# A two-layer feature-crossing kernel: the row sums of layer 0 and of layer 1 change engines

## The chip, the cores and the metric

The kernel runs on the 8 cores of one Trainium2 chip, each with an eighth of the batch and with no exchange between them. The metric is the device time of one execution in microseconds (us), taken on the slowest core; the median of three runs of the kernel before is 280.13 us (279.29 to 280.75).

## The reference, cut to what matters

The inputs are 1024 rows of 32 fields with 64 values each. Two layers form all products of a hidden vector with the fields, contract them with a weight, add a bias and take a Relu. What is given back is a sum over the 64 values: of the upper half of layer 0's output and of the whole of layer 1's.

```python
h = x0 = inputs                                    # (1024, 32, 64)
for i in range(2):
    z = einsum('bhd,bmd->bhmd', h, x0).reshape(batch, H * M, dim)
    out = relu(einsum('bcd,oc->bod', z, Ws[i]) + bs[i][None, :, None])
    if i == 0:
        h = out[:, :64, :]
        finals.append(out[:, 64:, :])
    else:
        finals.append(out)
return concatenate(finals, axis=1).sum(axis=-1)    # (1024, 192)
```

## The kernel before, in words

A core has 128 batch rows, 8192 columns of (row, value), cut into 16 chunks of 512 columns (8 rows of 64 values). A chunk c needs one item of layer 0, called (0, c, 0), and four items of layer 1, called (1, c, 0) to (1, c, 3). An item is a tile of products z with up to four columns of blocks (128 partitions by 512 each) that TensorE contracts with 128 by 128 weights. Layer 0 accumulates in the PSUM bank out0, layer 1 in the bank out1; both are used again by the next chunk. Chunk 14 of layer 1 uses out0, since layer 0 is done by then (bank1, line 204).

The order of the items is fixed by `order` (line 35) and in the steady part is: the four items of chunk c, then (0, c+3, 0), then the four of chunk c+1. Every engine walks this same list, and its own instruction order is written out by hand. Nothing reorders at run time; engines meet only through semaphores.

For most items a product is split in a rounded high part and a low rest. The stations of an item are:

- VectorE (DVE) multiplies (`products1`, line 496; `products0`, lines 474 and 479). It may run at most four items ahead of TensorE (RING, line 485).
- ScalarE (ACT) rounds z to its high part zh (`high`, line 301).
- GpSimd (POOL) subtracts to get the low part zl (line 456), item by item in list order. In the steady part this is three blocks for each layer-1 item, and one block for every second layer-0 item.
- TensorE (PE) contracts the high tiles twice (lines 623 and 624), one block in full precision (line 617), and last the low tiles (line 629), for which it waits for GpSimd. In odd chunks the fourth block of the first and the last item is split by ScalarE and VectorE instead ("in place", lines 304, 502 and 507), and the item ends with four low tiles instead of three.

After layer 0's bank is complete, ScalarE takes Relu of the lower 64 partitions into h (`relu_h`, line 315), which SP spreads by four DMAs for the next layer (line 250). Some items later it sums the upper 64 partitions (`sums0`, line 321): eight Relus of 64 columns each, written in place in the bank, each with an accumulated sum. TensorE waits for both (h_ready, sum0_ready) before it reuses out0.

After layer 1's bank is complete, ScalarE waits for the chunk's last item (group_done), takes one Relu of 128 by 512 into an SBUF tile r1 (`relu1`, line 362), and signals r1_ready, which frees the bank for TensorE (lines 639 and 646). VectorE later sums r1 by one reduction (`sums1`, line 530).

ScalarE's order in a steady chunk c is (lines 414 to 431):

```python
high((1, c, 0)); fetch(c + 3); relu1(c - 1); high((1, c, 1))
fetch_p(c + 1, 0); relu_h(c + 2); high((1, c, 2)); high((1, c, 3))
sums0(c + 2); high0(c + 3); fetch_p(c + 1, 1)
```

Here `fetch` (line 294) copies layer 0's field tile into PSUM, `fetch_p` (line 334) copies spread rows of h into PSUM, and `high0` rounds layer 0's products and copies its pair tile (lines 301 and 311).

Of the kernel before, what the change touches and what calls it, by code (L numbers as in the profile page):

```python
# [5 lines left out]
F32 = mybir.dt.float32  # L6
# [16 lines left out]
W0_PIECES = [slice(0, 1), slice(1, 3), slice(3, 5)]  # L23
W1_SPLIT = [0, 1, 2, 3]
LEAD = 3
HEAD_PLACES = [(0, 2), (1, 0), (1, 2)]


# [30 lines left out]
def build(nc, fields, spread, spread_v, picks, hpicks, w0, w1, takes, b0, b1, outT):  # L59
# [21 lines left out]
    with ExitStack() as ctx:  # L81
# [18 lines left out]
        h0_high, h0_low = pair_h[0:H, 0], pair_h[0:H, 1]  # L100
        hpicks_r = pair_l[0:H].rearrange("p (t o) -> p t o", o=P)

        h = sb("h", [H, 2, N])
        p_sb = sb("p_sb", [P, 2, 4, N])
        r1 = sb("r1", [P, N])

# [178 lines left out]
        def _(act):  # L285
# [26 lines left out]

            def relu_h(c):
                act.wait_ge(layer0_done, c + 1)
                nc.scalar.activation(h[:, c % 2], out0[0:H], ACT.Relu, bias=b0_sb[0:H]).then_inc(h_ready, 1)  # L315

            def sums0(c):

                for b in range(BPC):
                    row = out0[H:P, b * DIM:(b + 1) * DIM]  # L320
                    last = nc.scalar.activation(row, row, ACT.Relu, bias=b0_sb[H:P], accum_out=sum0[H:P, c * BPC + b:c * BPC + b + 1])  # L321
                last.then_inc(sum0_ready, 1)

            def fetch_p(c, half):
                some = slice(2 * half, 2 * half + 2)
# [26 lines left out]

            def round_h0():
                act.wait_ge(h_ready, 1)
                nc.scalar.activation(h0_high, h[:, 0], ACT.Copy).then_inc(h0_high_ready, 1)

            def relu1(c):
                act.wait_ge(group_done, turn[1, c, GROUPS - 1] + 1)
                if c > 0:

                    act.wait_ge(sum1_ready, c)
                nc.scalar.activation(r1[:], bank1(c), ACT.Relu, bias=b1_sb[:]).then_inc(r1_ready, 1)  # L362

            def high_w1(i):
                some = slice(4 * i, 4 * i + 4)
# [7 lines left out]
            round_h0()  # L373
            act.wait_ge(w0f_ready, 3)
            nc.scalar.activation(w0h[:], w0f[:], ACT.Copy).then_inc(w0h_ready, 1)
            sums0(0)
            high_w1(0)
            high_w1(1)
            high_w1(2)
# [1 line left out]
            high_w1(3)  # L381
            relu_h(1)
            high((1, 0, 3))
            sums0(1)
            fetch_p(1, 0)
            fetch_p(1, 1)
            relu1(0)
            high((1, 1, 0))
            relu_h(2)
            fetch(3)  # L390
            high((1, 1, 1))
            sums0(2)
            high0(3)
            high((1, 1, 2))
            fetch(4)
            high((1, 1, 3))
            fetch_p(2, 0)
            relu_h(3)
            sums0(3)
            high0(4)  # L400
            fetch_p(2, 1)
            high((1, 2, 0))
            relu1(1)
            high((1, 2, 1))
            fetch(5)
            relu_h(4)
            high((1, 2, 2))
            fetch_p(3, 0)
            high((1, 2, 3))
            sums0(4)  # L410
            high0(5)
            fetch_p(3, 1)

            for c in range(3, CHUNKS):
                high((1, c, 0))
                if c + 3 < CHUNKS:
                    fetch(c + 3)
                relu1(c - 1)
                high((1, c, 1))
                if c + 1 < CHUNKS:  # L420
                    fetch_p(c + 1, 0)
                if c + 2 < CHUNKS:
                    relu_h(c + 2)
                high((1, c, 2))
                high((1, c, 3))
                if c + 2 < CHUNKS:
                    sums0(c + 2)
                if c + 3 < CHUNKS:
                    high0(c + 3)
                if c + 1 < CHUNKS:  # L430
                    fetch_p(c + 1, 1)
            relu1(CHUNKS - 1)

        @block.gpsimd
        def _(pool):
# [23 lines left out]
        def _(dve):  # L459
# [9 lines left out]
            def products0(c):  # L469
                item = (0, c, 0)  # L470
                dve.wait_ge(qv_loaded[fields_of(c)], qv_count(c))
                dve.wait_ge(au_ready, c - HEAD + 1)
                dve.wait_ge(group_done, turn[item] - RING + 1)
                nc.vector.tensor_tensor(z[:, slot(item), 0:3], au_ps[:, 0].unsqueeze(1).to_broadcast([P, 3, N]), qv[:, fields_of(c), 0:3], ALU.mult).then_inc(z_ready, 1)  # L474
                if c > LEAD:
                    sums1(c - LEAD - 1)

                dve.wait_ge(z_ready, turn[item] + 1)
                nc.vector.tensor_tensor(au_ps[:], au_ps[:], qv[:, fields_of(c), 3:5], ALU.mult).then_inc(pair_ready, 1)  # L479
# [44 lines left out]
                dve.wait_ge(w0l_ready, 2)  # L524
                nc.vector.scalar_tensor_tensor(wuv[:], w0h[:, 4].bitcast(F32), takes_sb[:, 0:1], wuv_low[:], ALU.mult, ALU.add).then_inc(w0l_ready, 1)

            def sums1(c):

                dve.wait_ge(r1_ready, c + 1)
                nc.vector.tensor_reduce(sum1[:, c * BPC:(c + 1) * BPC], r1[:].rearrange("p (b d) -> p b d", d=DIM), AX_X, ALU.add).then_inc(sum1_ready, 1)  # L530

            nc.vector.memset(r1[:], 0.0).then_inc(zeros_ready, 1)
            dve.wait_ge(picks_loaded, 16)
# [10 lines left out]
            nc.vector.tensor_tensor(head_pairs[0], au_ps[0:PAIRS, 1], au[0:PAIRS, 0, 1], ALU.mult).then_inc(head_pairs_ready, 1)  # L544

            dve.wait_ge(h0_high_ready, 1)
            nc.vector.tensor_tensor(h0_low, h[:, 0], h0_high.bitcast(F32), ALU.subtract).then_inc(h0_low_ready, 1)
            for n, (layer, c, i) in enumerate(ORDER[1:], 1):
                if layer == 0 and c < HEAD:
                    dve.wait_ge(au_loaded[fields_of(c)], au_count(c))  # L550
                    dve.wait_ge(qv_loaded[fields_of(c)], qv_count(c))
                    if turn[layer, c, i] >= RING:
                        dve.wait_ge(group_done, turn[layer, c, i] - RING + 1)
                    head_products(c, slice(0, 4)).then_inc(z_ready, 1)
                    head_pair_products(c)
                elif layer == 0:
                    products0(c)
                else:
                    products1(c, i)
                lows_of(ORDER[n - 1])  # L560
                if (layer, c, i) == (1, 0, 1):
                    pair_weights()
                if in_place[layer, c, i]:
                    place_products((layer, c, i))
                if (layer, i) == (1, GROUPS - 1) and c + LEAD >= CHUNKS:
                    sums1(c - 1)
            lows_of(ORDER[-1])
            sums1(CHUNKS - 1)

        @block.tensor  # L570
        def _(pe):
# [20 lines left out]
            def head_contract(c):  # L592
                item = (0, c, 0)
                if c > 0:

                    pe.wait_ge(h_ready, c)
                    pe.wait_ge(sum0_ready, c)
                    pe.wait_ge(z_ready, turn[item] + 1)
                for j in range(4):
                    if c == 0:  # L600
                        if j in (0, 1, 3):
                            pe.wait_ge(w0f_ready, (j + 1) // 2 + 1)
                        if j < 3:
                            pe.wait_ge(q0_used, j + 1)
                        else:
                            pe.wait_ge(z_ready, 1)
                    last = nc.tensor.matmul(out0[:], w0f[:, j], z[:, slot(item), j], start=j == 0, stop=False)  # L607
                last.then_inc(group_done, 1)
                pe.wait_ge(head_pairs_ready, c + 1)
                nc.tensor.matmul(out0[:], w0f[0:PAIRS, 4], head_pairs[c], start=False, stop=True).then_inc(layer0_done, 1)  # L610
# [21 lines left out]
            def contract1(c, i):  # L632
                item = (1, c, i)
                if i == 0 and c == 0:

                    pe.wait_ge(a0_copied, 1)
                elif i == 0 and c < CHUNKS - 2:

                    pe.wait_ge(r1_ready, c)
                elif i == 0 and c == CHUNKS - 2:  # L640

                    pe.wait_ge(h_ready, CHUNKS)
                    pe.wait_ge(sum0_ready, CHUNKS)
                elif i == 0 and c == CHUNKS - 1:

                    pe.wait_ge(r1_ready, c - 1)
                wf, wh, wl = ([w[:, 4 * i + j] for j in range(4)] for w in (w1f, w1h, w1l))
                out, n, placed = bank1(c), pool_lows[item], [3] * in_place[item]
                if item == (1, 0, 0):
                    pe.wait_ge(first_group_half_ready, 1)  # L650
                if n:
                    pe.wait_ge(zh_ready, pool_count[item])
                    high_tiles(out, item, range(n), wh, wl, i == 0)
                last = float_tiles(out, item, range(n, 4 - len(placed)), wf, i == 0, i == GROUPS - 1 and not n and not placed)
                if placed:
                    pe.wait_ge(place_high_ready, place_count[item])
                    high_tiles(out, item, placed, wh, wl, False)
                if n:
                    pe.wait_ge(zl_pool_ready, pool_count[item])
                    last = low_tiles(out, item, range(n), wh, i == GROUPS - 1 and not placed)  # L660
                if placed:
                    pe.wait_ge(place_low_ready, place_count[item])
                    last = low_tiles(out, item, placed, wh, i == GROUPS - 1)
                last.then_inc(group_done, 1)

            def contract0(c):
                item = (0, c, 0)

                pe.wait_ge(h_ready, c)
                pe.wait_ge(sum0_ready, c)  # L670
                wf, wh, wl = ([w[:, t] for t in range(4)] for w in (w0f, w0h, w0l))
                n = pool_lows[item]
                if n:
# [88 lines left out]
```

## Time and profile before

| what | value |
|---|---|
| median of three runs | 280.13 us |
| the profiled execution, its own time | 278.86 us |
| its span, slowest core (first to last instruction) | 277.1 us |
| spans of the eight cores | 273.8 to 277.1 us |
| mean granted TensorE clock of the eight cores | 0.973 to 0.988 of full speed |
| instructions | 2868 |

The span leaves 1.8 us of the execution outside it. Times in the rows below count from the span's start. A line number (L301) is that of the kernel before. "PEld" is the weight load that precedes a matmul; "idle before" is what an engine waited for just ahead of an instruction.

### The profile page before, as it was taken

What the parts mean: (1) busy time and instruction counts of PE and PEld (TensorE: products, weight loads), DVE (VectorE), ACT (ScalarE), POOL (GpSimd) and SP (SyncE); (2) the same over time, 40 slices, a digit from 0 to 9 for tenths busy, and PEclk for the clock granted to TensorE, in tenths of its full rate; (3) what the DMA queues carried; (4) which work ended last, traced back from release to release, by engine and by line L of the source; (5) the groups of instructions that cost most, each with busy time, mean ns of one, the idle gap of its engine ahead of it and who ended that gap; (6) DMA issues with size and microseconds to landing.
All of it is one profiled execution on the core that took longest, in us unless ns stands there. A gap on an engine that the chain in (4) does not pass through costs nothing.

```text
span 277.1 us, 2868 instructions; the slowest of 8 cores (273.8 to 277.1 us)
## 1 busy us (share of the span) xinstructions
PE 262.1 (95%) x897; PEld 170.9 (62%) x897; DVE 235.0 (85%) x190; ACT 225.0 (81%) x446; POOL 229.2 (83%) x85
## 2 busy tenths in 40 slices
PE   6969949998899999999999999999999999999994
PEld 2524425555565767677666767677767766876763
DVE  2429944596999999999999999999999999999770
ACT  2452374769999999999999999999999999898460
POOL 4225293556898999999999999999999999998993
PEclk9997997999999999999999999999999999999999
DMA  4899579875899797877797979879795853250000
GB/s 111 226 240 226 129 156 221 202 217 129 191 255 238 177 205 185 189 205 185 198 183 206 182 202 170 246 156 218 175 187 128 183 124 85 48 108 2 0 0 9
DMA packets 16631, 45.02 MB, mean 162 GB/s; under 512 B 1992, under 2 KB 2312, under 8 KB 14696
## 3 DMA queue, kind: packets, MB, share of 16 engines
q1 hardware_dynamic: 16360, 44.47, 68.8%
q0 software_dynamic: 176, 0.13, 0.3%
q10 hardware_dynamic: 80, 0.23, 0.3%
q8 instruction: 7, 0.11, 0.2%
q14 instruction: 8, 0.07, 0.1%
HBM read 29.00 MB, written 0.10 MB: 105 GB/s over the span
## 4 chain that ended last, share of the span: by engine, by line
PE 70%; DVE 10%; POOL 8%; ACT 7%; issue 2%; DMA 1%; SPq 0%; DVEq 0%; ACTq 0%
PE out L617 19%; PE out L629 15%; PE out L623 14%; PE out L624 14%; POOL zl L456 6%; DVE z L496 5%; PE out L607 3%; ACT zh L301 2%; ACT out L321 2%; DMA p_sb<-fields 1%; POOL w1l L449 1%; PE out L685 1%; PE out L679 1%; PE out L686 1%; PE out L678 1%
## 5 line engine op out<-in xcount | busy, mean ns | idle before, releaser
L456 POOL TENSOR_TENSOR zl<-z,zh 128x1536 fp32r<-128x1536 f32 (+2 forms) x69 | 216.1, 3162 | 19.9 <-ACT zh L301 19.0
L496 DVE TENSOR_TENSOR z<-p_ps,qv 128x2048 f32<-128x2048 f32 (+1 forms) x63 | 131.0, 2103 | 3.6 <-ACT p_ps L334 3.6
L301 ACT ACTIVATE zh<-z 128x1536 fp32r<-128x1536 f32 (+2 forms) x69 | 92.3, 1345 | 16.3 <-DVE z L496 16.0
L623 PE MATMUL out<-zh,w1h 128*128 128x512 f32 x197 | 79.7, 405 | 0.9 <-ACT r L362 0.9
L624 PE MATMUL out<-zh,w1l 128*128 128x512 f32 x197 | 77.8, 395 | 0.0
L629 PE MATMUL out<-zl,w1h 128*128 128x512 f32 x197 | 71.1, 472 | 5.3 <-POOL zl L456 5.2
L617 PE MATMUL out<-z,w1f 128*128 128x512 f32 x118 | 60.2, 611 | 0.0
L629 PEld LDWEIGHTS out<-zl,w1h 128*128 128x128 f32 x197 | 36.5, 189 | 32.8 <-issue 16.4
L623 PEld LDWEIGHTS out<-zh,w1h 128*128 128x128 f32 x197 | 37.3, 189 | 12.1 <-issue 2.5
L624 PEld LDWEIGHTS out<-zh,w1l 128*128 128x128 f32 x197 | 37.3, 189 | 9.2 <-issue 1.0
L321 ACT ACTIVATE out<-out,b_sb 64x64 f32<-64x64 f32 x128 | 35.0, 274 | 0.4
L334 ACT ACTIVATE p_ps<-p_sb 128x1024 f32<-128x1024 f32 x30 | 30.6, 1021 | 2.5 <-DMA p_sb<-h 1.6
L474 DVE TENSOR_TENSOR z<-au_ps,qv 128x1536 f32<-128x1536 f32 x13 | 22.8, 1756 | 11.5 <-ACT au_ps L294 7.0
L617 PEld LDWEIGHTS out<-z,w1f 128*128 128x128 f32 x118 | 23.1, 196 | 11.5 <-issue 7.6
L617 PE MATMUL out<-z,w0f 128*128 128x512 f32 x60 | 27.7, 592 | 0.0
L321 ACT ACTIVATION_READ_ACCUMULATOR out<-out,b_sb 64x1 f32 x128 | 25.2, 197 | 0.2
L362 ACT ACTIVATE r<-out,b_sb 128x512 f32<-128x512 f32 x16 | 10.9, 681 | 12.0 <-PE out L629 12.0
L315 ACT ACTIVATE h<-out,b_sb 64x512 f32<-64x512 f32 x16 | 10.8, 677 | 10.5 <-PE out L610 8.8
L617 PEld LDWEIGHTS out<-z,w0f 128*128 128x128 f32 x60 | 11.3, 189 | 9.8 <-issue 8.9
L507 DVE TENSOR_TENSOR zl<-p_ps,zh 128x512 fp32r<-128x512 f32 x21 | 14.3, 683 | 2.8 <-ACT zh L304 2.8
L479 DVE TENSOR_TENSOR au_ps<-au_ps,qv 128x1024 f32<-128x1024 f32 x13 | 15.9, 1224 | 0.0
L530 DVE TENSOR_REDUCE sum<-r 128x8 f32<-128x512 f32 x16 | 10.8, 677 | 4.8 <-ACT r L362 4.8
(70 smaller groups left out, 199.3 us busy)
## 6 DMA issues: line engine op xcount, KB each, us to landing
qv<-fields SPq DMA_DIRECT2D x15, 1024.0 KB, 10.3
p_sb<-h SPq DMA_DIRECT2D x60, 256.0 KB, 4.5
au<-spread SPq DMA_DIRECT2D x13, 512.0 KB, 5.4
qv<-spread_v SPq DMA_DIRECT2D x13, 256.0 KB, 9.6
w1f<-w SPq DMA_DIRECT2D x4, 256.0 KB, 10.5
p_sb<-w SPq DMA_DIRECT2D x2, 256.0 KB, 7.9
au<-spread SPq DMA_DIRECT2D x2, 256.0 KB
p_sb<-picks ACTq DMA_DIRECT2D x1, 224.0 KB, 3.8
```

Source lines behind the costliest of these rows:

```text
L301: nc.scalar.activation(zh[:, slot(item), some], z[:, slot(item), some], ACT.Copy).then_inc(zh_ready, 1)
L321: last = nc.scalar.activation(row, row, ACT.Relu, bias=b0_sb[H:P], accum_out=sum0[H:P, c * BPC + b:c * BPC + b + 1])
L334: nc.scalar.activation(p_ps[:, some], p_sb[:, c % 2, some], ACT.Copy).then_inc(p_ready, 1)
L456: nc.gpsimd.tensor_tensor(zl[:, slot(item), some], z[:, slot(item), some], zh[:, slot(item), some].bitcast(F32), ALU.subtract).then_inc(zl ...
L474: nc.vector.tensor_tensor(z[:, slot(item), 0:3], au_ps[:, 0].unsqueeze(1).to_broadcast([P, 3, N]), qv[:, fields_of(c), 0:3], ALU.mult).the ...
L479: nc.vector.tensor_tensor(au_ps[:], au_ps[:], qv[:, fields_of(c), 3:5], ALU.mult).then_inc(pair_ready, 1)
L496: nc.vector.tensor_tensor(z[:, slot(item), 0:n], p.unsqueeze(1).to_broadcast([P, n, N]), q[:, 0:n], ALU.mult).then_inc(z_ready, 1)
L507: nc.vector.tensor_tensor(zl[:, slot(item), 3], p_ps[:, item[2]], zh[:, slot(item), 3].bitcast(F32), ALU.subtract).then_inc(place_low_read ...
L617: last = nc.tensor.matmul(out, w[j], z[:, slot(item), j], start=opens and j == 0, stop=closes and j == tiles[-1])
L623: nc.tensor.matmul(out, wh[j], zh[:, slot(item), j], start=opens and j == 0, stop=False)
L624: nc.tensor.matmul(out, wl[j], zh[:, slot(item), j], start=False, stop=False)
L629: last = nc.tensor.matmul(out, wh[j], zl[:, slot(item), j], start=False, stop=closes and j == tiles[-1])
```

## The change

Layer 1's sums go to ScalarE: for every chunk but the last, `relu1` is replaced by `sums1`, eight Relus of 128 partitions by 64 columns, in place in the chunk's PSUM bank, each with an accumulated sum. They stand where relu1 stood, and only the last of the eight signals sum1_ready, for which TensorE now waits before it reuses the bank. The last chunk keeps the one Relu into r1 and VectorE's reduction.

Layer 0's sums go to VectorE: h gets 128 partitions, relu_h covers all of them in one instruction, and one VectorE reduction over h's upper 64 partitions (`sums0`) takes the place of the eight Relus, which leave ScalarE's order. relu_h waits until the sums of two chunks earlier are done with its half of h. TensorE waits only for h_ready.

```diff
-        h = sb("h", [H, 2, N])
+        h = sb("h", [P, 2, N])
...
             def relu_h(c):
                 act.wait_ge(layer0_done, c + 1)
-                nc.scalar.activation(h[:, c % 2], out0[0:H], ACT.Relu, bias=b0_sb[0:H]).then_inc(h_ready, 1)
-            def sums0(c):
-                for b in range(BPC):
-                    row = out0[H:P, b * DIM:(b + 1) * DIM]
-                    last = nc.scalar.activation(row, row, ACT.Relu, bias=b0_sb[H:P], accum_out=sum0[H:P, c * BPC + b:c * BPC + b + 1])
-                last.then_inc(sum0_ready, 1)
+                if c > 1:
+                    act.wait_ge(sum0_ready, c - 1)
+                nc.scalar.activation(h[:, c % 2], out0[:], ACT.Relu, bias=b0_sb[:]).then_inc(h_ready, 1)
...
-            def relu1(c):
+            def sums1(c):
                 act.wait_ge(group_done, turn[1, c, GROUPS - 1] + 1)
-                if c > 0:
-                    act.wait_ge(sum1_ready, c)
-                nc.scalar.activation(r1[:], bank1(c), ACT.Relu, bias=b1_sb[:]).then_inc(r1_ready, 1)
+                for b in range(BPC):
+                    row = bank1(c)[:, b * DIM:(b + 1) * DIM]
+                    last = nc.scalar.activation(row, row, ACT.Relu, bias=b1_sb[:], accum_out=sum1[:, c * BPC + b:c * BPC + b + 1])
+                last.then_inc(sum1_ready, 1)
...
                 high((1, c, 0))
                 if c + 3 < CHUNKS:
                     fetch(c + 3)
-                relu1(c - 1)
+                sums1(c - 1)
                 high((1, c, 1))
...
                 high((1, c, 3))
-                if c + 2 < CHUNKS:
-                    sums0(c + 2)
                 if c + 3 < CHUNKS:
                     high0(c + 3)
...
-                if c > LEAD:
-                    sums1(c - LEAD - 1)
+                if c == HEAD + 2:
+                    sums0(c - 2)
+                if c >= HEAD + 2:
+                    sums0(c - 1)
...
-            def sums1(c):
-                dve.wait_ge(r1_ready, c + 1)
-                nc.vector.tensor_reduce(sum1[:, c * BPC:(c + 1) * BPC], r1[:].rearrange("p (b d) -> p b d", d=DIM), AX_X, ALU.add).then_inc(sum1_ready, 1)
+            def sums0(c):
+                dve.wait_ge(h_ready, c + 1)
+                nc.vector.tensor_reduce(sum0[H:P, c * BPC:(c + 1) * BPC], h[H:P, c % 2].rearrange("p (b d) -> p b d", d=DIM), AX_X, ALU.add).then_inc(sum0_ready, 1)
...
                     pe.wait_ge(h_ready, c)
-                    pe.wait_ge(sum0_ready, c)
...
                 elif i == 0 and c < CHUNKS - 2:
-                    pe.wait_ge(r1_ready, c)
+                    pe.wait_ge(sum1_ready, c)
```

The eight Relus of layer 0 leave the hand-written opening of ScalarE's order in the same way, and relu1(0) and relu1(1) there become sums1(0) and sums1(1). VectorE's first three reductions of layer 0 stand after the items (1, 0, 2), (1, 1, 0) and (1, 1, 3), and its last one after (1, 13, 3).

## Rows read from the trace of the kernel before

**Rows 1.** The page, busy time (share of the span) and instructions by engine
```profile
PE 262.1 (95%) x897; PEld 170.9 (62%) x897; DVE 235.0 (85%) x190; ACT 225.0 (81%) x446; POOL 229.2 (83%) x85
```
**Rows 2.** Busy time by stretch: PE, PEld, DVE, ACT, POOL, TensorE clock, DMA share, GB/s
```profile
160.00:175.00 15.00, 15.00 (x57) 10.25 (x56) 14.37 (x11) 14.18 (x29) 14.74 (x5) 1.00 0.82 187
```
**Rows 3.** The chain that ended last, in order of time: start us, us, what
```profile
63.78 0.28 ACT out L321
...
85.59 13.92 POOL zl L456 x4
99.56 1.20 PE out L629 x4
...
219.73 0.91 PE out L629 x4
```
**Rows 4.** Timeline of TensorE's weight loads at five ends of items
```profile
84.51 0.53 PEld L629 LDWEIGHTS out<-zl,w1h 128*128 128x128 f32 x3 [1.09 <-POOL zl L456]
85.08 0.41 PEld L617 LDWEIGHTS out<-z,w0f 128*128 128x128 f32 x2
...
100.36 0.19 PEld L623 LDWEIGHTS out<-zh,w0h 128*128 128x128 f32 x1
...
160.31 0.19 PEld L623 LDWEIGHTS out<-zh,w0h 128*128 128x128 f32 x1
...
163.64 0.19 PEld L623 LDWEIGHTS out<-zh,w1h 128*128 128x128 f32 x1
...
261.69 0.19 PEld L623 LDWEIGHTS out<-zh,w1h 128*128 128x128 f32 x1
```
**Rows 5.** Timeline of ACT, the Relus of chunks 14 and 15
```profile
262.12 0.69 ACT L362 ACTIVATE r<-out,b_sb 128x512 f32<-128x512 f32 x1 [2.87 <-PE out L629]
...
273.63 0.69 ACT L362 ACTIVATE r<-out,b_sb 128x512 f32<-128x512 f32 x1 [4.83 <-PE out L629]
```
**Rows 6.** Timeline of ACT, sums0(10), then chunk 8: start us, us, line
```profile
168.09 0.28 ACT L321 ACTIVATE out<-out,b_sb 64x64 f32<-64x64 f32 x1
...
170.65 1.03 ACT L311 ACTIVATE pair_h<-au_ps 128x1024 fp32r<-128x1024 f32 x1
...
175.85 0.69 ACT L362 ACTIVATE r<-out,b_sb 128x512 f32<-128x512 f32 x1
176.53 1.49 ACT L301 ACTIVATE zh<-z 128x1536 fp32r<-128x1536 f32 x1
```
**Rows 7.** Timeline of POOL, the five items from (1, 8, 0) on
```profile
160.09 17.60 POOL L456 TENSOR_TENSOR zl<-z,zh 128x1536 fp32r<-128x1536 f32 x5 [0.27 <-ACT zh L301]
178.09 11.72 POOL L456 TENSOR_TENSOR zl<-z,zh 128x1536 fp32r<-128x1536 f32 x4 [0.40 <-ACT zh L301]
```
**Rows 8.** Groups of instructions by line and form: busy us, mean ns of one, idle before
```profile
L456 POOL TENSOR_TENSOR zl<-z,zh 128x1536 fp32r<-128x1536 f32 x56 | 195.4, 3515 | 16.1 <-ACT zh L301 15.3
...
L321 ACT ACTIVATE out<-out,b_sb 64x64 f32<-64x64 f32 x128 | 35.0, 274 | 0.4
...
L321 ACT ACTIVATION_READ_ACCUMULATOR out<-out,b_sb 64x1 f32 x128 | 25.2, 197 | 0.2
...
L362 ACT ACTIVATE r<-out,b_sb 128x512 f32<-128x512 f32 x16 | 10.9, 681 | 12.0 <-PE out L629 12.0
...
L530 DVE TENSOR_REDUCE sum<-r 128x8 f32<-128x512 f32 x16 | 10.8, 677 | 4.8 <-ACT r L362 4.8
```
**Rows 9.** DMA issues: out, engine, count, KB each, us to landing
```profile
qv<-fields SPq DMA_DIRECT2D x15, 1024.0 KB, 10.3
p_sb<-h SPq DMA_DIRECT2D x60, 256.0 KB, 4.5
```
**Rows 10.** Timeline of POOL in the last chunks
```profile
220.06 28.08 POOL L456 TENSOR_TENSOR zl<-z,zh 128x1536 fp32r<-128x1536 f32 x9 [0.28 <-ACT zh L301]
...
251.91 12.94 POOL L456 TENSOR_TENSOR zl<-z,zh 128x1024 fp32r<-128x1024 f32 x5 [1.03 <-ACT zh L301]
265.27 6.95 POOL L456 TENSOR_TENSOR zl<-z,zh 128x1536 fp32r<-128x1536 f32 x2 [0.41 <-ACT zh L301]
```

More of the change, by code:

```diff
@@ L25 @@
 LEAD = 3
+SUMS0_AT = [(1, 0, 2), (1, 1, 0), (1, 1, 3)]
 HEAD_PLACES = [(0, 2), (1, 0), (1, 2)]
@@ L354, in round_h0 @@
                 act.wait_ge(h_ready, 1)
-                nc.scalar.activation(h0_high, h[:, 0], ACT.Copy).then_inc(h0_high_ready, 1)
-            def relu1(c):
+                nc.scalar.activation(h0_high, h[0:H, 0], ACT.Copy).then_inc(h0_high_ready, 1)
+            def sums1(c):
                 act.wait_ge(group_done, turn[1, c, GROUPS - 1] + 1)
-                if c > 0:
-                    act.wait_ge(sum1_ready, c)
-                nc.scalar.activation(r1[:], bank1(c), ACT.Relu, bias=b1_sb[:]).then_inc(r1_ready, 1)
+                for b in range(BPC):
+                    row = bank1(c)[:, b * DIM:(b + 1) * DIM]
+                    last = nc.scalar.activation(row, row, ACT.Relu, bias=b1_sb[:], accum_out=sum1[:, c * BPC + b:c * BPC + b + 1])
+                last.then_inc(sum1_ready, 1)
             def high_w1(i):
@@ L375, in _ @@
             nc.scalar.activation(w0h[:], w0f[:], ACT.Copy).then_inc(w0h_ready, 1)
-            sums0(0)
             high_w1(0)
@@ L383, in _ @@
             high((1, 0, 3))
-            sums0(1)
             fetch_p(1, 0)
             fetch_p(1, 1)
-            relu1(0)
+            sums1(0)
             high((1, 1, 0))
@@ L391, in _ @@
             high((1, 1, 1))
-            sums0(2)
             high0(3)
@@ L398, in _ @@
             relu_h(3)
-            sums0(3)
             high0(4)
@@ L402, in _ @@
             high((1, 2, 0))
-            relu1(1)
+            sums1(1)
             high((1, 2, 1))
@@ L409, in _ @@
             high((1, 2, 3))
-            sums0(4)
             high0(5)
@@ L431, in _ @@
                     fetch_p(c + 1, 1)
-            relu1(CHUNKS - 1)
+            act.wait_ge(group_done, turn[1, CHUNKS - 1, GROUPS - 1] + 1)
+            nc.scalar.activation(r1[:], bank1(CHUNKS - 1), ACT.Relu, bias=b1_sb[:]).then_inc(r1_ready, 1)
         @block.gpsimd
@@ L546, in _ @@
             dve.wait_ge(h0_high_ready, 1)
-            nc.vector.tensor_tensor(h0_low, h[:, 0], h0_high.bitcast(F32), ALU.subtract).then_inc(h0_low_ready, 1)
+            nc.vector.tensor_tensor(h0_low, h[0:H, 0], h0_high.bitcast(F32), ALU.subtract).then_inc(h0_low_ready, 1)
             for n, (layer, c, i) in enumerate(ORDER[1:], 1):
@@ L564, in _ @@
                     place_products((layer, c, i))
-                if (layer, i) == (1, GROUPS - 1) and c + LEAD >= CHUNKS:
-                    sums1(c - 1)
+                if (layer, c, i) in SUMS0_AT:
+                    sums0(SUMS0_AT.index((layer, c, i)))
+                if (layer, c, i) == (1, CHUNKS - LEAD, GROUPS - 1):
+                    sums0(CHUNKS - 1)
             lows_of(ORDER[-1])
-            sums1(CHUNKS - 1)
+            dve.wait_ge(r1_ready, 1)
+            nc.vector.tensor_reduce(sum1[:, BATCH - BPC:BATCH], r1[:].rearrange("p (b d) -> p b d", d=DIM), AX_X, ALU.add).then_inc(sum1_ready, 1)
         @block.tensor
@@ L637, in contract1 @@
                 elif i == 0 and c < CHUNKS - 2:
-                    pe.wait_ge(r1_ready, c)
+                    pe.wait_ge(sum1_ready, c)
                 elif i == 0 and c == CHUNKS - 2:
                     pe.wait_ge(h_ready, CHUNKS)
-                    pe.wait_ge(sum0_ready, CHUNKS)
                 elif i == 0 and c == CHUNKS - 1:
-                    pe.wait_ge(r1_ready, c - 1)
+                    pe.wait_ge(sum1_ready, c - 1)
                 wf, wh, wl = ([w[:, 4 * i + j] for j in range(4)] for w in (w1f, w1h, w1l))
@@ L669, in contract0 @@
                 pe.wait_ge(h_ready, c)
-                pe.wait_ge(sum0_ready, c)
                 wf, wh, wl = ([w[:, t] for t in range(4)] for w in (w0f, w0h, w0l))
```

## The prediction
> **What bounds the kernel now.** I read the busy table first, then one stretch of the steady part, the chain of waits, and last the timelines of ScalarE, GpSimd and TensorE around the end of a chunk's layer 1. The table [rows 1] shows four engines between 81% and 95%, so a share alone settles nothing. In the steady stretch [rows 2] TensorE works 15.00 of 15.00 us at full clock, and GpSimd 14.74: TensorE bounds, and GpSimd is close behind. The chain says the same in order of time [rows 3]: it runs through GpSimd up to 99.51 us (85.59 + 13.92) and from 99.56 us through TensorE. The reader is to see two equal points there, the last low tiles of (1, 3, 3), which end at 100.76, and of (1, 11, 3), which end at 220.64: eight chunks in 119.88 us, **14.985 us a chunk**.
>
> What the change touches is a loop. Call T(c) the moment when ScalarE finds chunk c's layer-1 bank complete. From T(c) ScalarE takes the Relu, then rounds (1, c+1, 1). Only then can GpSimd subtract (1, c+1, 1), and in its fixed order (1, c+1, 2) and (1, c+1, 3). TensorE ends the chunk with the low tiles of that last item, which is T(c+1). The links, each from a row:
>
> - GpSimd's end to T: TensorE starts 0.05 us after it [rows 3]; three low tiles last 0.57 us (84.51 to 85.08), four 0.80 (99.56 to 100.36) until the next item's weights [rows 4]; ScalarE starts 0.43 us after that (261.69 to 262.12 [rows 4, 5]). Together 1.05 or 1.28.
> - The Relu: the next instruction starts 0.68 us later (175.85 to 176.53 [rows 6]).
> - The rounding until GpSimd starts: 1.56 us (176.53 to 178.09 [rows 6, 7]).
> - Three GpSimd items of 3.515 us [rows 8]: 10.55 us. The run of five in 17.60 us [rows 7] gives 3.52 each.
>
> The loop is 13.84 us into an even chunk and 14.07 into an odd one, mean **13.96**. It has 1.03 us of room under TensorE's 14.985, which is why no wait shows today.
>
> **The change part by part.** Layer 1's eight Relus take the Relu's place in this loop. The nearest rows are the eight of layer 0 now, same columns, on 64 partitions: from the first to the next ScalarE instruction 2.56 us (168.09 to 170.65 [rows 6]), the reads of the accumulator overlapping the next Relu. Bounds: 0.68 us if eight cost no more than the one Relu, and 3.77 us if every Relu and every read were serial (8 times 274 plus 197 ns [rows 8]). I take 2.56, as engine, columns and place in PSUM are the same and the Relu of 128 partitions by 512 shows no surcharge in its 681 ns. That is 1.88 us more on the loop: 15.72 into an even chunk, 15.95 into an odd one, mean **15.83**, now above TensorE's 14.985. Each pass then costs 0.85 us more, and the wait moves to TensorE's low tiles of the last item (line 629), for GpSimd.
>
> The rows show an ACTIVATE of 64 columns at 274 ns, and eight with their reads at 2.56 us. The Trainium skill, "ScalarE: Activation LUTs", section "What ACT_TABLE_LOAD costs", gives 280 ns plus 0.833 ns a column with a pointer bias, and 93 ns of overlap between neighbours. By that eight would take an estimated 2.02 us, and the sum would be about 6 us smaller, some 284 us; these rows include the accumulator's reads, so the sum stays with them.
>
> Layer 0's eight Relus leave ScalarE. They stood late in the chunk, before high0, and ScalarE is not what the loop waits for there: after the rounding of (1, c+1, 1) it has 10.55 us of GpSimd cover for the rest of its list. So 2.56 us a chunk off ScalarE gives nothing in the steady part. It does remove work ahead of the field copy (fetch) and the rounding of (1, c+1, 0), so that ScalarE stands ready at T. relu_h on 128 partitions has the form of the old Relu, 681 ns: nothing.
>
> VectorE gives up sixteen reductions of 677 ns [rows 8] and gets sixteen plus the last one: 0.68 us in all, hidden, as its busy time is 14.37 of 15 us [rows 2] and the pass gets longer. Its new wait for h_ready is for a relu_h that stands two roundings back in ScalarE's order; behind it queue the pair products and, through them, high0. relu_h's new wait is for a reduction two chunks old: nothing. TensorE loses its waits on sum0_ready; in the steady part the chain runs through no wait of it, so I cost that at nothing. Its new wait for the bank comes after layer 0's item, which takes 3.33 us (160.31 to 163.64 [rows 4]) and begins 0.43 us ahead of T, so the bank is wanted at T + 2.90 and free at T + 2.6: covered by 0.3 us.
>
> What ScalarE does after the sums starts 1.88 us later within a pass: fetch_p, relu_h and with it SP's four spreads, and behind these in SP's queue the next field load. The spreads land in 4.5 us and are read about a pass later; the fields land in 10.3 us [rows 9] and are used about 13 us after issue in the longer pass. Both stay covered, the second by some 2 us.
>
> **The opening.** One set of layer 0's Relus stands on the chain at 63.78 us [rows 3] and another soon after; 5.12 us go and twice 1.88 come in (chunks 1 and 2), so T(2) comes up to 1.36 us earlier. From there the loop already bounds: T(2) to T(3) took 15.28 us (85.08 + 0.43 to 100.36 + 0.43 [rows 4]) and needs 15.95, leaving 0.69; ScalarE's field copy ahead of sums1(2) may eat the rest. I take -0.4 for T(3), with -1.4 and 0 as ends.
>
> **The sum.** Eight passes from T(3) to T(11) give 8 times 0.85, **6.8 us**; with the opening, 6.4. Into chunk 12 both kernels need about the same, since (1, 12, 3) has one GpSimd block. But GpSimd's unbroken run of nine items, 220.06 to 248.14 [rows 10], starts its second item at 223.58, 2.9 us after T(11), and afterwards at T(11) + 2.56 + 1.56, 1.2 us later. So (1, 13, 3) leaves GpSimd at 248.14 + 6.4 + 1.2 = 255.7 and T(13) is 257.0. Next pass: 2.56, a rounding of two blocks (1.1, an estimate from 1.56 for three), seven GpSimd blocks at 12.94 / 11 us [rows 10], 8.2, and 1.05: T(14) is 269.9, against 262.12 [rows 5], **+7.8**. Last pass: 1.9 us more ahead of GpSimd's final two items, which end at 272.22 [rows 10], 0.1 us before they hold up TensorE: the last Relu moves from 273.63 [rows 5] by 7.8 + 1.9 - 0.1, **+9.6 us**. The profiled execution took 278.86 us, 1.27 under the median of the three runs; 9.6 more is 288.5 beside it, and **289.7 us** beside the median of 280.13.
>
> **The rivals.** 0.5% (1.4 us) is about what a measurement of this kernel can tell from no change.
>
> *No change, 280.1 us.* TensorE works 15.00 of 15.00 us, its instructions stay the same, and if the loop kept inside its 1.03 us of room, a chunk would still take 14.985 us. For it: no row shows this loop waiting. Against it: it needs 1.88 where 1.03 is free, and GpSimd idles only 0.27 and 0.40 us before a rounding [rows 7]. It decides if a pass stays at or under 14.99. The Trainium skill, "Perfetto Trace Analysis", section "Identifying the Most-Contended Engine", names the engine of the highest occupancy as the bottleneck; here that is TensorE at 95%, and by that rule this would be the outcome. Chance 0.08.
>
> *Faster, 277.0 us.* The eight Relus on the other bank would have to come in under 0.68 + 1.03 = 1.71 us, 0.21 each. Then no pass grows, and the opening keeps 5.12 less twice 1.03, 3.1 us. For it: both sets on the opening's chain do go. Against it: the spacing is 0.29 us and more [rows 6]. Chance 0.09.
>
> *Much slower, about 303 us.* On 128 partitions the reads do not overlap: 3.77 us instead of 2.56, 1.21 more in each of the eleven passes that count above (eight, and those ahead of chunks 13, 14 and 15), 13.3 us on top. TensorE would then also wait at the bank. Against it: the rows of 64 partitions. Chance 0.05.
>
> **How the numbers follow.** My forecast, the loop at about 15.8 us, has 0.78. Its own range: if the reads were free, eight take 2.19 us (8 times 274 ns), 0.37 less in eleven passes, 4.1, and with the full gain in the opening another 1.0: 284.6. At the other end a spacing a quarter wider adds 0.56 in eleven passes, 6.2: 295.9. To hold 8 in 10 I let the range reach down to no change: 280.0 to 296.0. Faster 0.09, within 0.5% 0.08, slower 0.83.
>
> **What would show it.** Right: TensorE's equal points lie 15.7 to 16.0 us apart; GpSimd idles over 1 us a chunk before line 456's (1, c+1, 1), released by the rounding; TensorE waits at the low tiles of a chunk's last item; ScalarE's sums start on TensorE's end and span about 2.56 us. VectorE's wait for TensorE before layer 0's products grows. Wrong: passes of 14.99 us, or GpSimd without new idle time; a TensorE wait at the first item of a chunk, released by the sums, would mean that the bank and not the loop decides; a wait of VectorE on fields, that the later loads were not covered.

## The result, and the profile after

The changed kernel takes 289.26 us (median of four runs, 287.44 to 289.33) where the kernel before takes 279.71: **a ratio of 1.032, with a 95% interval from 1.027 to 1.038**. The profiled execution took 289.32 us with a span of 287.5 us, on core 7; the cores span 283.5 to 287.5 us. The forecast was 289.7, slower. Medians and ratios in this text leave out slow executions, which are over 1.5% above the kernel's fastest, most of them with a lower granted clock on one die.

The busy table of the page, which answers to [rows 1]:

```profile
PE 264.8 (92%) x897; PEld 169.4 (59%) x897; DVE 242.1 (84%) x191; ACT 208.3 (72%) x415; POOL 228.9 (80%) x85
```

TensorE and GpSimd do the same work as before, in the same number of instructions. ScalarE lost 16.7 us of work, more than any engine gained, and the kernel became slower.

The waits between 85 and 245 us (total us, times, longest):

```profile
POOL zl L447 <- ACT zh L302: 15.5, 11, 3.5
...
PEld out L624 <- POOL zl L447: 12.0, 18, 1.1
DVE z L465 <- PE out L624: 7.8, 10, 1.4
...
PEld out L618 <- ACT out L358: 4.1, 2, 3.8
```

GpSimd waits for ScalarE's rounding, TensorE's low tiles wait for GpSimd, and VectorE waits for TensorE. The first two rows are links of the prediction's loop; the third is the wait of VectorE that it named as a sign. In the kernel before, the same three waits are short, from 85 to 235 us:

```profile
DVE z L474 <- PE out L629: 4.5, 9, 0.6
POOL zl L456 <- ACT zh L301: 3.4, 8, 1.1
...
PEld out L629 <- POOL zl L456: 1.1, 3, 0.6
```

The last row of the changed kernel is TensorE's wait for the bank: two times in the whole stretch, once for 3.8 us in the opening, so the bank is not what sets a chunk's length.

One pass of the loop, from T(4) to T(5). ScalarE first: the sums of chunk 4 and the rounding behind them, then the sums of chunk 5.

```profile
119.20 0.29 ACT L358 ACTIVATE out<-out,b_sb 128x64 f32<-128x64 f32 x1 [0.39 <-PE out L624]
...
121.25 0.32 ACT L358 ACTIVATE out<-out,b_sb 128x64 f32<-128x64 f32 x1
...
121.54 1.52 ACT L302 ACTIVATE zh<-z 128x1536 fp32r<-128x1536 f32 x1
...
134.88 0.29 ACT L358 ACTIVATE out<-out,b_sb 128x64 f32<-128x64 f32 x1
```

GpSimd in the same stretch, whose idle time answers to [rows 7]:

```profile
107.73 13.85 POOL L447 TENSOR_TENSOR zl<-z,zh 128x1536 fp32r<-128x1536 f32 x4 [1.28 <-ACT zh L302]
123.14 15.16 POOL L447 TENSOR_TENSOR zl<-z,zh 128x1536 fp32r<-128x1536 f32 x5 [1.56 <-ACT zh L302]
138.81 13.84 POOL L447 TENSOR_TENSOR zl<-z,zh 128x1536 fp32r<-128x1536 f32 x4 [0.51 <-ACT zh L302]
```

And the chain that ended last, in order of time, which answers to [rows 3]:

```profile
123.14 10.46 POOL zl L447 x3
133.64 1.20 PE out L624 x4
...
141.25 1.76 DVE z L465
...
149.35 1.02 ACT au_ps L295
150.38 0.84 ACT out L358 x6
...
154.23 10.46 POOL zl L447 x3
164.73 1.20 PE out L624 x4
...
226.97 1.20 PE out L624 x4
```

The reader is to see how the pass adds up. The sums start at 119.20 with ScalarE waiting for TensorE (the 0.39). They hold the rounding to 121.54, 2.34 us. GpSimd starts at 123.14 after idling 1.56 us, needs 10.46 for its three items, and TensorE's low tiles start 0.04 us after that. T(5) is 134.88, a pass of 15.68 us. From the end of (1, 5, 3) at 134.84 to that of (1, 11, 3) at 228.17 are six chunks in 93.33 us, **15.555 us a chunk** against 14.985 before (14.95 by the marks below). The chain now alternates: into odd chunks it goes through the sums and GpSimd all the way. On the way to T(6) it comes from VectorE's layer-0 products over ScalarE's field copy, which ends just when the sums could start (150.38). Both branches are equal to 0.1 us there, so the prediction's "ScalarE stands ready at T" holds with nothing to spare.

For the rest of the text I use four marks in each core's timeline of ScalarE: the start of its first Relu on the finished layer-1 bank of chunks 0, 3, 11 and 15. The table has the median over the eight cores of the profiled execution, in us.

| kernel | T(0) | T(0) to T(3) | T(3) to T(11) | T(11) to T(15) |
|---|---|---|---|---|
| before | 44.6 | 55.7 | 119.6 | 52.7 |
| the change | 43.3 | 59.0 | 124.4 | 55.9 |
| e1, both sums on VectorE | 43.1 | 57.6 | 121.6 | 52.2 |
| e2, four Relus of 128 | 43.3 | 56.4 | 120.7 | 53.2 |
| e3b, twelve Relus | 42.4 | 60.2 | 133.8 | 60.4 |
| e4, fields first | 43.3 | 55.6 | 124.4 | 55.9 |
| e5, rounding first | 44.1 | 63.4 | 139.3 | 56.3 |
| e6, opening only | 43.1 | 55.6 | 119.4 | 52.7 |
| e7, first two sums | 42.9 | 55.7 | 119.6 | 52.7 |

T(0) differs by some 3 us between cores of one run (42.4 to 45.7 before, 41.4 to 44.6 after). The steady stretch and the last chunks agree on all cores to 0.1 us in both kernels. By these marks the change costs 3.3 us in the opening after T(0), 4.8 in the steady part and 3.2 in the last chunks, and T(0) itself lies 1.3 us earlier.

The opening. The first rows are VectorE's timeline of the changed kernel, then a weight load of TensorE.

```profile
77.73 1.76 DVE L465 TENSOR_TENSOR z<-au_ps,qv 128x1536 f32<-128x1536 f32 x1 [2.76 <-DMA qv<-spread_v]
79.52 1.28 DVE L523 TENSOR_REDUCE sum<-h 64x8 f32<-64x512 f32 x2
80.83 1.23 DVE L472 TENSOR_TENSOR au_ps<-au_ps,qv 128x1024 f32<-128x1024 f32 x1
...
89.90 0.19 PEld L618 LDWEIGHTS out<-zh,w1h 128*128 128x128 f32 x1 [3.81 <-ACT out L358]
```

VectorE came early to chunk 5's products and waited 2.76 us for the fields. Then two reductions stood ahead of the pair product, where one had stood before. The products behind that pair and ScalarE's field copy (86.43 to 87.45) stand ahead of the sums of chunk 2 on the chain that ended last, so these came late, and TensorE waited 3.81 us for the bank. On all eight cores VectorE waits here, 1.6 to 3.3 us. In the kernel before, the same products start without a wait at nearly the same time:

```profile
77.89 1.76 DVE L474 TENSOR_TENSOR z<-au_ps,qv 128x1536 f32<-128x1536 f32 x1
```

The last piece of this load lands at 77.87 us there, 0.02 us ahead of its use (0.02 to 1.0 on the eight cores). It was hidden to within a hair before, and the products that use it could come only that much earlier.

### The profile page after: what moved, and what is told of

Same layout as the page of the kernel before. It is cut to its first block, busy times and chain, and to the rows that moved or that the text cites. A ratio compares the mean times of both kernels' runs of the same rounds, so it can differ in the third digit from the quotient of the medians.

```text
span 287.5 us, 2837 instructions; the slowest of 8 cores (283.5 to 287.5 us)
## 1 busy us (share of the span) xinstructions
PE 264.8 (92%) x897; PEld 169.4 (59%) x897; DVE 242.1 (84%) x191; ACT 208.3 (72%) x415; POOL 228.9 (80%) x85
## 4 chain that ended last, share of the span: by engine, by line
POOL 24%; PE 23%; ACT 17%; DVE 14%; DMA 9%; SPq 6%; issue 4%; POOLq 1%; DVEq 0%; ACTq 0%
POOL zl L447 24%; ACT out L358 7%; PE out L624 7%; PE out L612 6%; ACT zh L302 6%; DMA qv<-fields 5%; DVE z L489 5%; PE out L618 4%; DVE z L465 4%; DMA qv<-spread_v 4%; PE out L619 4%; DVE au_ps L472 2%; ACT au_ps L295 2%; POOLq L82 1%; PE out L602 1%
## 5 line engine op out<-in xcount | busy, mean ns | idle before, releaser
L302 ACT ACTIVATE zh<-z 128x1536 fp32r<-128x1536 f32 (+2 forms) x69 | 93.5, 1377 | 15.1 <-DVE z L489 14.2
L618 PE MATMUL out<-zh,w1h 128*128 128x512 f32 x197 | 80.7, 410 | 5.0 <-ACT out L358 4.5
L624 PE MATMUL out<-zl,w1h 128*128 128x512 f32 x197 | 69.1, 462 | 9.4 <-POOL zl L447 8.9
L358 ACT ACTIVATE out<-out,b_sb 128x64 f32<-128x64 f32 x120 | 34.9, 298 | 7.6 <-PE out L624 7.1
L312 ACT ACTIVATE pair_h<-au_ps 128x1024 fp32r<-128x1024 f32 x13 | 13.3, 1026 | 21.0 <-DVE au_ps L472 21.0
L358 ACT ACTIVATION_READ_ACCUMULATOR out<-out,b_sb 128x1 f32 x120 | 26.1, 217 | 0.0
L305 ACT ACTIVATE zh<-p_ps 128x512 fp32r<-128x512 f32 x21 | 12.9, 615 | 3.4 <-DVE p_ps L495 3.4
L319 ACT ACTIVATE h<-out,b_sb 128x512 f32<-128x512 f32 x16 | 11.4, 714 | 4.7 <-PE out L605 4.7
```

The source lines that it names most:

```text
L302: nc.scalar.activation(zh[:, slot(item), some], z[:, slot(item), some], ACT.Copy).then_inc(zh_ready, 1)
L358: last = nc.scalar.activation(row, row, ACT.Relu, bias=b1_sb[:], accum_out=sum1[:, c * BPC + b:c * BPC + b + 1])
L618: nc.tensor.matmul(out, wh[j], zh[:, slot(item), j], start=opens and j == 0, stop=False)
L624: last = nc.tensor.matmul(out, wh[j], zl[:, slot(item), j], start=False, stop=closes and j == tiles[-1])
```

## The experiments

My theory: the eight Relus stand between T and the rounding of the next chunk's second item, on a loop through GpSimd whose room was 1 us. The rivals: VectorE's reductions of layer 0 cost the time, or TensorE's wait for the bank does. For the opening: chunk 5's fields hold it.

**e1, one half of the change.** Layer 0 stays on VectorE, layer 1 returns to one Relu and a reduction there.

```diff
 def sums1(c):
     act.wait_ge(group_done, turn[1, c, GROUPS - 1] + 1)
-    for b in range(BPC):
-        row = bank1(c)[:, b * DIM:(b + 1) * DIM]
-        last = nc.scalar.activation(row, row, ACT.Relu, bias=b1_sb[:], accum_out=sum1[:, c * BPC + b:c * BPC + b + 1])
-    last.then_inc(sum1_ready, 1)
+    if c > 0:
+        act.wait_ge(sum1_ready, c)
+    nc.scalar.activation(r1[:], bank1(c), ACT.Relu, bias=b1_sb[:]).then_inc(r1_ready, 1)
```

> Layer 0's half of the change alone: its sums stay on VectorE, layer 1 goes back to one Relu of 128 by 512 on ScalarE and a reduction on VectorE. Loop theory (the sums between the bank's end and the next rounding cost the time): the loop falls from 15.55 to about 13.9 us, passes from chunk 3 to 11 return to 14.95 to 15.1 us (VectorE's 14.4 us per chunk grows by 0.6 and may just bind), the time is 278.5 to 281. Rival (moving layer 0's sums to VectorE costs the time): the time stays at 287 to 290.

Measured: 281.75 us, ratio 1.007 (1.003 to 1.011). Most of the loss is gone: the steady part falls from 124.4 to 121.6 us, the last chunks from 55.9 to 52.2. It does not fall to 119.6. The busy time of 30 us of the steady part (PE, PEld, DVE, ACT, POOL, clock, DMA share, GB/s) shows why:

```profile
145.00:175.00 30.00, 29.83 (x111) 20.46 (x110) 29.75 (x24) 23.01 (x24) 28.79 (x10) 1.00 0.82 193
```

VectorE works 29.75 of 30 us, and the chain that ended last stays on VectorE from 105 to 200 us. With both reductions it has become the bound, at 15.2 us a chunk. I had named that as possible; the time is 0.75 us above the range I gave. So VectorE's reductions do cost 0.25 us a chunk here, where it keeps layer 1's sums as well. In the change itself VectorE waits for TensorE instead; e2 tests the rival there.

**e2, a smaller dose.** Four Relus of 128 columns; half of the sums are left out.

```diff
-    for b in range(BPC):
-        row = bank1(c)[:, b * DIM:(b + 1) * DIM]
+    for b in range(0, BPC, 2):
+        row = bank1(c)[:, b * DIM:(b + 2) * DIM]
```

> The changed kernel with four Relus of 128 columns instead of eight of 64 per chunk of layer 1, so half of layer 1's sums are left out and the others cover two rows. Estimated length of the four: 1.4 us instead of 2.34. Loop theory: 15.55 - 0.95 = 14.6 us, under TensorE's 14.985, so passes return to about 14.97 us, GpSimd is no longer waited for, and of the 9.6 us some 4.6 of the steady part and 2.5 of the last chunks go: 281.5 to 284. Rival (the sums cost nothing in the steady part, VectorE's reductions do): 288 to 290.

Measured: 281.07 us, ratio 1.004 (1.001 to 1.007), 0.4 us under the range. ScalarE's timeline gives the four at 1.36 us:

```profile
148.53 0.33 ACT L358 ACTIVATE out<-out,b_sb 128x128 f32<-128x128 f32 x1
...
149.55 0.35 ACT L358 ACTIVATE out<-out,b_sb 128x128 f32<-128x128 f32 x1
149.89 1.50 ACT L302 ACTIVATE zh<-z 128x1536 fp32r<-128x1536 f32 x1
```

The busy time of TensorE over the same 30 us is full again (29.41 us in the change):

```profile
145.00:175.00 30.00, 30.00 (x112) 20.63 (x112) 29.18 (x22) 24.45 (x38) 28.92 (x10) 1.00 0.79 193
```

VectorE's reductions and TensorE's wait on sum1_ready are as in the change; only the length of the sums differs, by 0.98 us. It takes 3.7 us from the steady part and 2.7 from the last chunks. What VectorE's reductions can still cost here is the rest to the kernel before: 120.7 against 119.6 us in the steady part, some 0.1 us a chunk.

**e3b, a larger dose.** Four more Relus ahead of the eight.

```diff
+    for b in range(4):
+        nc.scalar.activation(r1[:, b * DIM:(b + 1) * DIM], bank1(c)[:, b * DIM:(b + 1) * DIM], ACT.Relu, bias=b1_sb[:], accum_out=spare[:, 4 * c + b:4 * c + b + 1])
     for b in range(BPC):
```

> The changed kernel with twelve Relus instead of eight per chunk of layer 1: four more, with sums, ahead of the eight, into spare tiles; about 1.16 us more. Loop theory: every pass grows by 1.16 us to 16.7, so T(3) to T(11) takes 133.7 us, and the time grows by eleven times 1.16 to about 302. Rival (TensorE's wait for the bank sets the pass): the bank is free at T + 3.5 and wanted at T + 2.9, a pass of 15.6 us, T(3) to T(11) unchanged at 124 to 125, 289 to 292.

Measured: 304.77 us in a single run. T(3) to T(11) takes 133.8 us, 16.72 a chunk, where 133.7 was expected. ScalarE's timeline gives the twelve at 3.48 us:

```profile
138.81 0.32 ACT L358 ACTIVATE r<-out,b_sb 128x64 f32<-128x64 f32 x1 [0.75 <-PE out L627]
...
142.29 1.55 ACT L303 ACTIVATE zh<-z 128x1536 fp32r<-128x1536 f32 x1
```

The waits between 100 and 235 us:

```profile
PEld out L627 <- POOL zl L450: 19.0, 23, 1.1
...
PEld out L621 <- ACT out L361: 6.5, 8, 1.2
```

TensorE does wait for the bank now, once a chunk, 0.8 us on average. A bank that set the pace would have given 124 to 125 us. From 117 to 201 us the chain that ended last goes over the sums, the rounding, three GpSimd items and the low tiles in every chunk and never over this wait, so it lies in a gap that GpSimd leaves anyway.

**e4, the field load of the opening.** One exchange in SP's order.

```diff
+    if c == 1:
+        load_qv(c + 4)
     spread_h(c + 2)
-    if c + 4 < CHUNKS:
+    if 1 < c and c + 4 < CHUNKS:
         load_qv(c + 4)
```

> The changed kernel with one exchange in SP's order: chunk 5's field loads are issued ahead of the spreads of chunk 3, 3 us earlier. Theory of the opening (VectorE waits 2.8 us for these fields at 77.7 us, and that takes back what the opening gained): T(2) and T(3) come 2 to 2.8 us earlier and the end with them: 286.5 to 287.5. Rival (the opening is held by ScalarE or the bank anyway, or GpSimd's order absorbs it): 289.

Measured: 286.15 us, ratio 1.023 (1.017 to 1.028), 3.1 us less than the change. T(0) to T(3) falls from 59.0 to 55.6 us, and every later stretch stays the same to 0.1 us. VectorE's products for chunk 5 now follow without a wait, on all eight cores:

```profile
75.82 1.75 DVE L467 TENSOR_TENSOR z<-au_ps,qv 128x1536 f32<-128x1536 f32 x1
```

So with this load early the opening's loss is gone, although the sums are as long as in the change and the double reduction still stands ahead of the pair. The load alone doesn't make the loss either: e2 leaves it in its place, VectorE waits 0.8 to 2.5 us for it, and with its short sums T(0) to T(3) is 56.4 us. The 3.4 us come of the late load and the long sums together.

**e5, the rounding ahead of the sums.** The obvious repair of the loop.

```diff
-    sums1(c - 1)
     high((1, c, 1))
+    sums1(c - 1)
```

> The changed kernel with the rounding of (1, c, 1) ahead of the sums of chunk c-1 in ScalarE's order, for chunks 3 to 15. The loop through GpSimd then loses the 2.34 us of the sums, but the bank comes free 1.5 us or more later, at about T + 4, where TensorE wants it at T + 2.9. Bank theory: TensorE now waits at the first item of every chunk, some 1.1 us or more, passes of 16.1 us or more, 291 to 297. If the bank did not matter, passes would return to 14.97 us and the time to about 284.

Measured: 310.98 us in a single run, far over my range. TensorE's weight loads at the first items of two chunks, and VectorE's wait between 100 and 235 us:

```profile
144.89 0.19 PEld L618 LDWEIGHTS out<-zh,w1h 128*128 128x128 f32 x1 [2.88 <-ACT out L358]
...
161.96 0.19 PEld L618 LDWEIGHTS out<-zh,w1h 128*128 128x128 f32 x1 [1.98 <-ACT out L358]
```

```profile
DVE z L465 <- PE out L624: 18.8, 7, 4.4
```

The bank theory holds here, as expected for this order: TensorE waits 2 to 3 us a chunk for the sums. The size was off, since I counted the bank alone. VectorE may run only four items ahead, so a late TensorE makes its products late, and the rounding that now stands ahead of the sums waits for those. Sums, bank, products and rounding form a second loop, 17.4 us a chunk (139.3 / 8); from 130 to 200 us the chain that ended last goes round it and never through GpSimd. Neither of the two places tried for ScalarE's sums is cheap.

**e6, a version that is to beat both.** Layer 0's sums of chunks 0 to 4 alone are reduced on VectorE, with e4's exchange, and the reductions of chunks 3 and 4 stand behind the pair product instead of ahead of it; all other sums stay as in the kernel before.

```diff
+    rows = P if c < EARLY else H          # EARLY = 5
+    nc.scalar.activation(h[0:rows, c % 2], out0[0:rows], ACT.Relu, bias=b0_sb[0:rows]).then_inc(h_ready, 1)
...
+    if c + 2 < CHUNKS:
+        late_sums0(c + 2)                 # the eight Relus of before
```

> A version that is to beat both: VectorE reduces layer 0's sums of chunks 0 to 4 only, from the wide h; from chunk 5 on layer 0 is summed on ScalarE and layer 1 on VectorE as in the kernel before; chunk 5's field loads go ahead of chunk 3's spreads. Loop theory: passes and the last chunks as before (119.6 and 52.7 us), and the opening up to T(3) takes 53 to 54.5 us where it took 55.6 before: 277.5 to 279, ratio 0.992 to 0.998. Rival (something else holds the opening, the spreads for example): 280, ratio 1.

Measured: 277.71 us against 279.35, ratio **0.993 (0.990 to 0.997)**, 0.7% faster than the kernel before. The gain is not where I expected it. T(0) to T(3) takes 55.6 us, as before; T(0) lies 1.5 us earlier, and the steady part is 0.2 us shorter. The chain that ended last runs through VectorE from 58.65 to 88.08 us, with three of the moved reductions on it:

```profile
61.57 0.68 DVE sum L534
...
80.75 1.28 DVE sum L534 x2
```

So some of what ScalarE gives up in the opening comes back on VectorE; how much was not tried. The profiled execution took 279.48 us, among the longest of this kernel, so its stretches can be read but not its gain. e7 asked whether the gain lies ahead of T(0).

**e7, the first two sums alone.** The kernel before, with only chunks 0 and 1 of layer 0 reduced on VectorE (EARLY = 2) and SP's order unchanged.

> The kernel before with only the layer-0 sums of chunks 0 and 1 moved from ScalarE to VectorE reductions; no other order is changed. In e6 the times after T(0) equal those of before, and T(0) lay 1.5 us earlier, so the theory is that e6's gain comes from ScalarE's opening ahead of T(0), where the eight Relus of chunk 0 stand ahead of the rounding of layer 1's weights. Theory: T(0) about 1.3 us earlier than in the kernel before, the rest as before, 277.5 to 278.6, ratio 0.992 to 0.997. Rival (the gain of e6 lies in chunks 2 to 4, or T(0) is chance of the loads): 279.7, ratio 1.

Measured: 278.25 us against 279.1, ratio 0.997 (0.995 to 0.999). T(0) is 42.9 us, 1.7 earlier than in the profiled execution of before, and the medians of all later stretches equal before's to 0.1 us. The place fits. The size is only some half of what e6 gained, and the intervals of the two overlap.

The time is that of the slowest core; the middle one says more. The median of the eight cores' spans is 274.6 us in e7 (274.2 to 274.7 over its executions) where the kernel before has 276.3 (275.9 to 276.9). In e6 it is 274.55 (273.9 to 275.0) against 276.5 (275.3 to 277.4). So on such a core the first two sums alone give 1.7 us of e6's 1.9 or so. The field load explains part of the rest: in e7, which leaves it in its place, VectorE waits for chunk 5's fields on three of the eight cores of the profiled execution, 0.5 to 1.2 us, and T(0) to T(3) is 56.2 to 58.0 us on these; in e6 no core waits. Which of the two sums gives the gain was not separated.

## Why the prediction came out, and where it missed

**The mechanism was right.** The loop from T over the sums, the rounding, three GpSimd items and the low tiles became longer than TensorE's chunk. The dose shows it: sums of 1.36, 2.34 and 3.48 us give 15.09, 15.55 and 16.72 us a chunk. From 2.34 upward the slope is one (1.14 us more of sums, 1.17 more a chunk). At 1.36 the loop is under TensorE's time, and the chunk stays near it. TensorE waits at the low tiles, as forecast, and the bank is free in time in the steady part.

**The steady part was mis-sized: 4.8 us instead of 6.8.** The term "the eight take 2.56" was 2.34 us, the three GpSimd items 10.46 instead of 10.55, the link from rounding to GpSimd 1.60 instead of 1.56. Together that is 0.27 less a pass, 2.2 in eight. So passes are 15.55 us long and not the 15.7 to 16.0 that the prediction named as its sign.

The Trainium skill, "ScalarE: Activation LUTs", section "What ACT_TABLE_LOAD costs", led to an estimate of 2.02 us for the eight; the trace lies between this and my row. Neighbours start 0.29 us apart with their reads, where the page's figures make an estimated 0.24. For the columns they agree: 64 more cost 0.05 us in e2, and the page's 0.833 ns a column gives 0.053.

**The opening failed: T(3) at -0.4 us was the step, and +2.0 came** (1.3 earlier at T(0), 3.3 lost after it). I counted what ScalarE's chain gains and not what is late next. I had weighed the field loads for the steady pass only, and in the opening chunk 5's load was hidden to within a hair. VectorE's wait on fields, one of the signs I had named for being wrong, came there. e4 shows it: with sums of this length 3.4 us of the opening hang on the load's place in SP's queue. The pass from T(2) to T(3) was misread too. I took both marks 0.43 us behind TensorE's end, 15.28 us apart; but ScalarE comes to chunk 2's Relu later, from its field copy:

```profile
85.89 1.02 ACT L294 ACTIVATE au_ps<-au 128x1024 f32<-128x1024 f32 x1
86.84 0.68 ACT L362 ACTIVATE r<-out,b_sb 128x512 f32<-128x512 f32 x1
...
101.34 0.67 ACT L362 ACTIVATE r<-out,b_sb 128x512 f32<-128x512 f32 x1
```

So this pass took 14.50 us before, and the forecast 15.95 would have cost 1.45 us there and not 0.67.

**The last chunks came as worked out,** 3.2 us forecast after T(11) and 3.2 measured. That the end is right is luck in part: +9.6 us was met because the opening's miss (2.4 us too low) and the steady part's (2.0 too high) nearly cancel. By its terms the sum was off by 2 us twice.

**The rivals.** "No change" rested on room in the loop, and there was too little. The Trainium skill, "Perfetto Trace Analysis", section "Identifying the Most-Contended Engine", points at the engine of the highest occupancy; TensorE stayed that, at 92%. For TensorE's headroom the page asks for the busy share of the weight loads, 59% here [PEld], which would leave VectorE, at 84%. Neither is the engine whose order set the time, ScalarE at 72%. "Faster" fell with the 2.34 us, and its gain in the opening was taken by the load. "Much slower" fell too: the reads overlap on 128 partitions as on 64 (0.29 us from Relu to Relu in both).

## What to carry to other kernels

Where four engines pass each item on in turn, a step costs what it adds between the event that starts it and the next engine's start, not what it adds to its engine's busy time: here 16.7 us less work made the kernel 9.6 us slower. Write the loop down link by link with its room before moving work, and the second loop that closes if the order is turned round. Ahead of a gain in the opening, look for the transfer that lands just in time today.

## What the runs showed of the hardware that I had not expected

Eight accumulating Relus of 64 columns took 2.56 us until the next instruction on partitions 64 to 127 [rows 6], and 2.34 us on all 128. After the last Relu's start the next instruction of another kind starts 0.29 us later (121.25 to 121.54), as soon as one more Relu would. From the second Relu to the last, both forms start one every 0.29 us. The narrow form is longer at its ends: 0.40 us from the first Relu to the second and 0.43 from the last to the next instruction (168.09, 168.49, 170.22 and 170.65 us), against 0.31 and 0.29. What makes it so was not tried, and it stays open.
